# Expert layers: logits after all transposes, gate and shared weights prepared between other tiles; causal layer: swap matrix rounded behind the first tiles

## The diff under test

In the expert layers all eight transposes are issued before any logits product. ScalarE rounds the gate weights after tile 3 instead of ahead of tile 0, and VectorE's gate remainder follows tile 4 instead of tile 0. ScalarE's parts of the shared weights are dealt to tiles 5, 6 and 7 as 1, 2 and 2 instead of 2, 2 and 1. In the causal layer the wait for the swap matrix, its rounding and the half-precision identity stand after the first five tiles on ScalarE instead of before them.

```diff
@@ -341,6 +341,7 @@
             table_done, zeroed, token_done, rows_ready = sem("table_done"), sem("zeroed"), sem("token_done"), sem("rows_ready")
             POOL_TILES = 2
             COUNT_AT = 3
+            GATE_AT = 3
             SHARED_RAW = EARLY - 1
             shared = raw[:, SHARED_RAW * W_COLS:(SHARED_RAW + 1) * W_COLS]
             SHARED_PARTS = [slice(k * 2 * FI, (k + 1) * 2 * FI) for k in range(KT)] + [slice(GU_COLS, W_COLS)]
@@ -437,12 +438,10 @@
                     product(nc, logits[c][:, :], [(gate_hi[:, k, :], gate_lo[:, k, :], m.xt_hi[:, k, cols], m.xt_lo[:, k, cols])
                                                   for k in range(KT)]).then_inc(logits_done, 1)
 
-                for t in range(T // NCH + 1):
+                for t in range(T):
                     transpose_tile(m, pe, nm, turn[t % 2], t)
-                logits_of(0)
-                for t in range(T // NCH + 1, T):
-                    transpose_tile(m, pe, nm, turn[t % 2], t)
-                logits_of(1)
+                for c in range(NCH):
+                    logits_of(c)
 
                 def count():
 
@@ -503,11 +502,12 @@
                         act.wait_ge(y_done, b - 1)
                     nc.scalar.copy(zt_hi[s][:, :], turn[s][:, 0:FI]).then_inc(zt_hi_done, 1)
 
-                act.wait_ge(gate_in, 16)
-                nc.scalar.copy(gate_hi[:, :, :], gate_raw[:, :, :]).then_inc(gate_hi_done, 1)
-                parts = {T - 3: SHARED_PARTS[0:2], T - 2: SHARED_PARTS[2:4], T - 1: SHARED_PARTS[4:]}
+                parts = {T - 3: SHARED_PARTS[0:1], T - 2: SHARED_PARTS[1:3], T - 1: SHARED_PARTS[3:]}
                 for t in range(T):
                     hi_tile(m, act, nm, turn[t % 2], t)
+                    if t == GATE_AT:
+                        act.wait_ge(gate_in, 16)
+                        nc.scalar.copy(gate_hi[:, :, :], gate_raw[:, :, :]).then_inc(gate_hi_done, 1)
                     if t == T - 3:
                         act.wait_ge(raw_in[SHARED_RAW], 32)
                     for cols in parts.get(t, []):
@@ -660,7 +660,7 @@
 
                 nc.vector.memset(ones[:, :], 1.0).then_inc(ready, 1)
                 def between(t):
-                    if t == 0:
+                    if t == GATE_AT + 1:
                         dve.wait_ge(gate_hi_done, 1)
                         nc.vector.tensor_tensor(gate_lo[:, :, :], gate_raw[:, :, :], gate_hi[:, :, :].bitcast(F32),
                                                 ALU.subtract).then_inc(gate_w, 1)
@@ -1656,11 +1656,11 @@
                                                  bias=b_qkv[:, j:j + 1]).then_inc(v_read, 1)
 
                     act.dma_start(swap_raw[:, :], m.dram["swap"]).then_inc(swap_in, 16)
+                    for t in range(HALF_T + 1):
+                        hi_tile(m, act, nm, xp[t % 2], t)
                     act.wait_ge(swap_in, 16)
                     nc.scalar.copy(swap[:, :], swap_raw[:, :]).then_inc(swap_done, 1)
                     nc.scalar.copy(ident[:, :], m.ident[:, :]).then_inc(consts, 1)
-                    for t in range(HALF_T + 1):
-                        hi_tile(m, act, nm, xp[t % 2], t)
                     act.wait_ge(c_in, 48)
                     for n in range(UNITS + 4):
                         if n < UNITS:
```

## What the kernel has to compute

```python
def expert_layer(x):                        # layers 1 and 3, on x = layernorm(x)
    scores = sigmoid(x @ gate_w.T) + bias   # 1024 x 16: the "logits" are x @ gate_w.T
    topk_w, topk_idx = top_k(scores, 4)
    ...
    g = einsum('th,eih->eti', x, Wg); u = einsum('th,eih->eti', x, Wu)
    z = silu(g) * u
    out = einsum('eti,ehi->th', z * cw, Wd)
    return out + silu(x @ Sg.T) * (x @ Su.T) @ Sd.T     # the shared expert: every token

def causal_layer(x):                        # layer 2, on x = layernorm(x)
    qkv = x @ w_qkv.T + b_qkv
    q, k = rope(q), rope(k)                 # the rotation is a matmul with the swap matrix
    ...
```

## Baseline

| what | value |
|---|---|
| median of 3 runs | 1246.97 us (1246.63 to 1247.03) |
| the profiled execution | 1245.4 us, its span 1243.6 us |
| mean granted TensorE clock | 0.933 of full speed |
| busy share of the span | PE 88%, PEld 58%, DVE 73%, ACT 57%, POOL 43% |
| expert weights, issue to landing (median) | gate and up 1024 KB: 6.0 us; down 512 KB: 8.1 us |

### Profiler output for the unedited kernel

The page is one execution under the profiler, slowest core; times in us unless marked ns, Lnnn a source line. Parts: engine busy times, 40 slices in busy tenths (PEclk is TensorE's granted clock), DMA queues, the critical chain, the costliest instruction groups (busy, mean ns, idle before and its releaser), DMA issues. The chain is left out here.

```text
span 1243.6 us, 20053 instructions
## 1 busy us (share of the span) xinstructions
PE 1094.1 (88%) x5654; PEld 715.5 (58%) x5655; DVE 905.3 (73%) x1780; ACT 704.3 (57%) x1223; POOL 531.3 (43%) x524
## 2 busy tenths in 40 slices
PE   4979999999297899999998697999999938878597
PEld 3857777777174233333335485777777725466454
DVE  5879888888477888888843587988888845534632
ACT  3248888787234277777773223887888714324152
POOL 4345666665456133332221235566666553130200
PEclk9989999999687599999999898999999968989899
DMA  9367899854806202222000456789976480000001
GB/s 347 129 223 196 214 249 274 196 108 63 221 26 177 45 14 37 47 42 40 10 2 1 187 212 230 188 205 265 268 178 110 68 219 1 1 1 1 0 1 68
DMA packets 61655, 151.14 MB, mean 122 GB/s; under 512 B 11072, under 2 KB 15872, under 8 KB 57088
## 3 DMA queue, kind: packets, MB, share of 16 engines
q1 hardware_dynamic: 38064, 95.77, 23.3%
q0 software_dynamic: 21056, 50.07, 20.7%
q10 hardware_dynamic: 2448, 4.26, 0.9%
HBM read 104.89 MB, written 44.97 MB: 121 GB/s over the span
## 5 line engine op out<-in xcount | busy, mean ns | idle before, releaser
L829 POOL DMA_INDIRECT moe_acc_rows<-xn,moe_token_of x94 | 207.7, 2210 | 148.6 <-ACT xn L934 135.5
L989 DVE TENSOR_TENSOR moe_w_lo<-moe_raw,moe_w_hi 128x1536 fp32r<-128x1536 f32 x92 | 161.8, 1758 | 60.1 <-ACT moe_w_hi L923 59.8
L2063 ACT ACTIVATE causal_prob<-causal_sc 128x512 f32<-128x512 f32 (+3 forms) x384 | 165.6, 492 | 60.8 <-PE causal_sc L1969 58.7
L923 ACT CAST moe_w_hi<-moe_raw 128x1536 fp32r x92 | 135.7, 1475 | 75.9 <-issue 74.3
L853 PE MATMUL moe_gu<-moe_w_hi,xt_hi 128*128 128x512 f32 x282 | 149.7, 531 | 0.6 <-DVE moe_w_lo L989 0.6
L1950 PE MATMUL causal_mx<-ks,causal_qs 96*128 96x512 bf16 (+3 forms) x384 | 130.7, 354 | 11.4 <-PEq L1559 6.4
L1969 PE MATMUL causal_sc<-causal_qs,ks 99*128 99x512 bf16 (+3 forms) x384 | 120.5, 333 | 3.9 <-ACT causal_prob L2063 1.8
L853 PE MATMUL moe_gu<-moe_w_hi,xt_lo 128*128 128x512 f32 x282 | 112.0, 397 | 0.0
L853 PE MATMUL moe_gu<-moe_w_lo,xt_hi 128*128 128x512 f32 x282 | 111.1, 394 | 0.0
L1901 POOL TENSOR_SCALAR_AFFINE_SELECT causal_prob<-causal_prob 128x512 f32<-128x512 f32 x64 | 40.7, 636 | 155.6 <-ACT causal_prob L2063 155.6
L845 PE MATMUL moe_gu<-moe_raw,xn 128*128 x188 | 98.0, 603 | 1.5 <-DVE xn L965 1.5
(11 more groups left out here) (323 smaller groups left out, 2684.4 us busy)
## 6 DMA issues: line engine op xcount, KB each, us to landing
moe_raw<-in_w_gu SPq DMA_DIRECT2D x34, 1024.0 KB, 6.0
moe_raw<-in_w_down SPq DMA_DIRECT2D x34, 512.0 KB, 8.1
causal_qs<-causal_parts SPq DMA_DIRECT2D x48, 128.0 KB, 3.7
moe_acc_rows<-moe_zeros SPq DMA_DIRECT2D x2, 2304.0 KB, 17.3
moe_acc_rows<-x SPq DMA_DIRECT2D x18, 256.0 KB, 2.3
moe_xn_rows<-xn SPq DMA_DIRECT2D x2, 2048.0 KB, 10.8
x<-moe_acc_rows SPq DMA_DIRECT2D x16, 256.0 KB, 6.7
xn<-moe_acc_rows ACTq DMA_DIRECT2D x16, 256.0 KB, 7.4
```

Source lines behind the costliest of these rows:

```text
L829: pool.indirect_dma_start(acc_rows[a], bass.IndirectOffsetOnAxis(ap=token_of[:, b - 3:b - 2].bitcast(U32), axis=0), out_rows[(b - 3) % OUT ...
L923: nc.scalar.copy(w_hi[1 - s][:, :, :], raw[:, bass.ds(at + SPLIT_AT, GU_COLS - SPLIT_AT)].rearrange("p (k n) -> p k n", k=SPLIT)).then_inc ...
L989: nc.vector.tensor_tensor(w_lo[1 - s][:, :, :], raw[:, bass.ds(at + SPLIT_AT, GU_COLS - SPLIT_AT)].rearrange("p (k n) -> p k n", k=SPLIT), ...
L2063: nc.scalar.activation(prob[u % PROBS][:, h, o:CH], sc[(u * QPK + h) % BANKS][:, o:CH], ACT.Exp, scale=SCALE).then_inc(exp_done, 1)
```

## A guess before measuring

The prediction took a tile's round trip, TensorE to ScalarE to VectorE and back, to bound each opening; 3.5 + 4.6 + 2.3 = 10.4 us, less a little for shared weights, gave 1237 us, range 1232 to 1243.5.

## Measured

The edit saved 1.1% of the run time.

The kernel after takes 1233.24 us (median of 4 runs, 1230.77 to 1235.53) against 1247.0 us before (1246.63 to 1247.69): a ratio of 0.9889, 95% interval 0.9876 to 0.9902, or 13.8 us less. The execution that was profiled is the fastest of the four, 1230.77 us, with a span of 1229.0 us. The profiled execution before has a span of 1243.6 us, so the two profiles lie 14.6 us apart, a little more than the medians.

A forecast was written before the change was run, and what follows sets the result against it.

The forecast's parts named there:

- The causal opening: Causal layer's head: the first tile no longer waits for the swap matrix on ScalarE, 3.5 us less.
- The waits of the expert layers: TensorE's idling before the second logits, 2.3 us in each layer; second layer's head wait for gate weights, 2.3 us more.
- The logits' 24 matmuls stay as they are: Logits products in the expert layers: the 24 matmuls stay unchanged, with no gain counted for them.
- The deduction for shared weights asked for earlier: Expert layers: ScalarE may wait for shared weights asked for earlier, holding tiles 6 and 7; a little off the sum.
- The way to slower, a low clock through the logits and the first shared tiles: Both expert layers: TensorE's clock stays low, giving back more than the sum, 1250 us; slower by over 0.2%: chance 0.04.

## Looking back

### Why the prediction was right, and where it was short

The main cause of the 13.8 us is that three openings became shorter, by 3.69, 3.32 and 6.40 us in the profiled executions, 13.4 us together, and that the stretches between them stayed as they were. Of the 13.4 us, 9.5 are waits that went, and 3.9 are the same matmuls in less time, for the most part at a higher granted clock. The prediction had 1237 us, from 10.4 us of waits less a little.

**The causal opening (forecast 3.5 us): right.** ScalarE had waited for the swap matrix with the first tile already transposed. With this part alone the opening went from 13.05 to 9.73 us and the kernel took 1241.82 us, by the ratio 3.9 less than before. The row before (swap matrix rounded at 338.36 us, transpose done by 334.67) was enough to see it: the tile's cast came only behind that rounding, at 338.76. The Trainium skill says why ("Perfetto Trace Analysis", section "Tensor Engine Instruction (MATMUL, LD_WEIGHTS)"): "ACT/DVE/GPSIMD are strict FIFO" (ACT is ScalarE). The trace agrees: the cast of a tile that had been ready for some 4 us stood behind the wait.

**The waits of the expert layers (forecast 2.3 and 4.6 us): right, a little high.** The forecast took 2.3 us in each layer for TensorE's idling ahead of the second logits product, and in the second layer 2.3 us more for ScalarE's wait for the gate weights ahead of the first tile. Take the logits products out of the openings, and these went from 23.29 to 21.18 us in the first layer and from 13.25 to 9.22 in the second: 2.1 and 4.0 us. (The 2.3 us at the head are a little high by the forecast's own row too: 700.83 less 698.73 is 2.1.) But the sum took each wait as worth what it showed, wherever the others stand, and that it came out so near is in part luck. With TensorE's order moved alone these stretches lost 1.65 and 1.78 us, not 2.33 each. With the gate and shared weights moved alone the kernel took 1247.02 us, no gain at all (ratio 1.0, 0.9987 to 1.0014): in the old order the first logits of the first layer then waited for the gate remainder (2.09 us of idling), and the waits grew by 0.90 us in that layer and shrank by 0.85 in the second, while the logits of the first layer took 1.46 us more. The whole change without its gate part took 1237.2 us; the gate part then shortened the waits by 0.47 us in the first layer and by 2.52 in the second. The head's wait is won in full only when the logits come last.

**"The logits' 24 matmuls stay as they are": the step that was mis-sized.** They are as many, but no longer as long. In the first expert layer both products took 5.03 + 4.06 = 9.09 us and take 7.51 after; in the second 4.32 + 4.45 = 8.77 and 6.40 after. That is 3.95 us that the sum put at nothing; with the waits 0.9 us smaller than counted, the openings came out 3.0 us above the 10.4. Before, TensorE idled 1.05 and 2.33 us between the products, its granted clock fell from 2.4 to 1.2 GHz in the course of the second (in the first layer it is 0.50 of full speed from 29.80 us to 32.38), and its matmuls then started 0.43 us apart instead of 0.23. After, they follow each other without a break, and from the eleventh matmul on (first layer) or the fifth (second) they stay 0.23 us apart, at a granted clock of 1.00. The second twelve matmuls account for 3.05 of the 3.95 us. That the gap was the reason there was shown by filling it: with 13 more matmuls in each expert layer, and no wait removed, the second products took 2.85 and 2.87 us instead of 4.06 and 4.45, at a granted clock of 1.00. The other 0.90 us lie in the first twelve, where the level rises earlier; in the kernel with the filled gaps the second layer's first product also got 0.51 us shorter, with nothing changed ahead of it in its layer, so these 0.90 us are not shown to be the change's doing. The Trainium skill describes such a clock ("TensorE: Matmul & The Clock Gate", Part 1): "the default state is throttled, and activity releases the throttle". The traces agree as far as they go: with the gap open the level fell, and with TensorE kept at work in it, it did not.

**What came back for free, and what is not settled.** The kernel with the filled gaps was 3.1 us shorter in its openings, but its time was that of before (1245.65 us, ratio 0.9992, 0.998 to 1.0004). In its profile 1.90 us were lost between the causal layer's first projection and the second expert layer, most of it where the same product, after the same 1.03 us of idling, ran at the lower clock; and in half of its runs the time outgrew the span by about 1 us more than before. So the 3.9 us are shown in the openings of one profiled execution of each kernel. For the whole change some of them seem to reach the time: it fell by 12.2 to 15.5 us (the 95% interval), more than the 9.5 us of waits, and the mean granted clock of its four runs was 0.935 to 0.938, against 0.929 to 0.934 in 28 runs of the kernel before. How much, over many runs, is open; the profiled execution of the kernel after was the fastest of its four.

**The deduction for shared weights asked for earlier: not needed.** The forecast took a little off in case ScalarE would wait for them. In the second layer its cast of the first shared part (697.28 us) followed directly on that of tile 5 (696.80), with no wait for a transfer.

**The way to slower, a low clock through the logits and the first shared tiles (forecast 1250 us): possible, but not here.** With the gate and shared weights moved alone, the matmuls of both products of the first layer started 0.43 us apart to the last, 5.26 and 5.29 us in all, and the shared expert started 2.36 us later than before. With the new order the level rose within the first eleven matmuls and held.

### What to carry to other kernels

Look at the head of every stage for an engine that waits, in program order, for a transfer that the first tile doesn't need, and put that wait behind the tiles: two such waits were worth 3.3 us and, behind the new order, 2.5 us. Before two removed waits are added up, ask what the consumer then waits for: the gate weights' new place was worth nothing in the time until the logits came last. And when a matmul product moves next to another, size its matmuls at both clock levels, since with the gap of 2.33 us ahead of it closed, the second product took 2.7 us instead of 4.06 and 4.45.

### What the runs showed of the hardware that was not expected

The same product of 12 matmuls took 2.85 us (with the gaps before it filled) and 5.29 us (with the gate weights moved alone), at granted clocks of 1.00 and 0.50. The fall lagged: before, the second product of the first layer began 0.23 us per matmul after 2.33 us of idling, and slowed only from its seventh matmul on. The level also differed for the same work after the same idle time: in the causal layer's last product, 0.39 us a matmul in one kernel and 0.63 in another, with 1.03 us of idling ahead of it in both. The stretch from the causal layer's first projection to the second expert layer, the same work in all these kernels (but for two short casts that move with the swap matrix), took 350.7 to 351.1 us in four of the profiled executions and 353.0 to 353.1 in three, and in these three the causal layer's last product began at 0.63 us a matmul. A difference of 2 us between two profiles of these kernels can come from this alone.
